# One decoder layer on one core: the transfers of the negated maxima move from SP's queue to ACT's, and the orders of all engines are new

## What was changed

The entry `d` leaves the list of SP and its code; it is now in the list of ACT, nearly always right behind the copy `Mc` whose result it sends, sometimes with one exponential or copy in between. The DMA itself is the same, and so is the semaphore on which `E` waits. In addition the lists of all five engines have a new order up to about the last group of self attention; from there on they are the same. The numbers of operations and of transfers don't change.

```diff
 ORDER_ACT = """
-qh:0 kh:0 qm:0 vc:0 km:0 qc:1 kc:1 vc:1 qc:2 kc:2 xkc:0 Mc:0:0 e:0:0:0 qc:3 e:0:0:1 kc:3 e:0:0:2 e:0:0:3 Mc:0:1 e:0:0:4 Mc:0:2 e:0:1:0
-e:0:1:1 e:0:1:2 e:0:1:3 e:0:1:4 e:0:2:0 e:0:2:1 t:0:s:0 e:0:2:2 Mc:0:3 e:0:2:3 e:0:2:4 Mc:1:0 e:0:3:0 e:0:3:1 e:0:3:2 e:0:3:3 e:0:3:4
...
+qh:0 kh:0 qm:0 vc:0 km:0 qc:1 kc:1 vc:1 kc:2 qc:2 Mc:0:0 d:0:0 xkc:0 e:0:0:0 qc:3 e:0:0:1 e:0:0:2 Mc:0:1 d:0:1 e:0:0:3 kc:3 e:0:0:4 e:0:1:0
+Mc:0:2 d:0:2 e:0:1:1 e:0:1:2 e:0:1:3 e:0:1:4 e:0:2:0 t:0:s:0 e:0:2:1 e:0:2:2 Mc:0:3 d:0:3 e:0:2:3 e:0:2:4 e:0:3:0 e:0:3:1 e:0:3:2 e:0:3:3
+Mc:1:0 d:1:0 Mc:1:1 e:0:3:4 d:1:1 t:0:s:1 vc:2 e:1:0:0 e:1:0:1 e:1:0:2 e:1:0:3 Oc:0:s e:1:0:4 Mc:1:2 d:1:2 e:1:1:0 e:1:1:1 e:1:1:2 e:1:1:3
...
 ORDER_SP = """
-fq:0:0 fk:0:0 fk:0:1 fq:0:2 fk:0:2 fq:0:1 consts rows fq:1:0 fk:1:0 fq:1:1 fk:1:1 fq:1:2 fk:1:2 tok:0 later d:0:0 fxk:0:1 xrows fxk:0:0
-clear:0 fxk:0:2 d:0:1 clear:1 d:0:2 clear:2 clear:3 clear:4 d:0:3 clear:5 d:1:0 clear:6 clear:7 fk:2:1 fq:2:0 fq:2:1 fq:2:2 fk:2:2 d:1:1
-fk:2:0 d:1:2 d:1:3 tok:1 d:2:0 fx:0:0 fx:0:1 fk:3:2 fx:0:2 fk:3:1 d:2:1 fq:3:1 fk:3:0 fq:3:0 fq:3:2 d:2:2 tok:2 d:2:3 xd:0:0 fx:1:0 xd:0:1
...
+fq:0:0 fk:0:0 fq:0:1 fk:0:1 fk:0:2 fq:0:2 consts rows fk:1:0 fq:1:0 fk:1:1 fq:1:1 fk:1:2 fq:1:2 xrows clear:0 later fxk:0:0 tok:0 clear:1
+fxk:0:1 fxk:0:2 clear:2 clear:3 clear:4 clear:5 clear:6 clear:7 fk:2:2 fk:2:0 fk:2:1 fq:2:2 fq:2:1 fq:2:0 tok:1 fx:0:0 fx:0:1 fx:0:2 fk:3:0
...
 ORDER_POOL = """
-q1:1 k1:1 q2:1 k2:1 q3:1 k3:1 q4:1 k4:1 s:0:0 xk1:0 xk2:0 xk3:0 q1:2 k1:2 q2:2 k2:2 q3:2 k3:2 q4:2 k4:2 s:0:1 xk4:0 s:0:2 s:0:3 s:1:0 s:1:1
...
+k1:1 q1:1 k2:1 q2:1 k3:1 q3:1 k4:1 q4:1 s:0:0 q1:2 k1:2 q2:2 xk1:0 q3:2 xk2:0 q4:2 s:0:1 k2:2 xk3:0 k3:2 xk4:0 k4:2 s:0:2 s:0:3 s:1:0 s:1:1
...
@@ block.sync
-                if name == "d":
-                    g = what[2]
-                    wait_read(sp, ("M", b, g))
-                    sp.dma_start(stack[b % 2][TOP::8, 0, 2 * g:2 * g + 2, :], nm_rows["s"][:, g, :]).then_inc(max_in["s"][g], 16)
@@ block.scalar
+                if name == "d":
+
+                    g = what[2]
+                    wait_read(act, ("M", b, g))
+                    act.dma_start(stack[b % 2][TOP::8, 0, 2 * g:2 * g + 2, :], nm_rows["s"][:, g, :]).then_inc(max_in["s"][g], 16)
```

More of the change, by code:

```diff
@@ L43 @@
 ORDER_PE = """
[L44 to L67, removed]
@@ L68 @@
-XU:3:1:1@1 XU:3:1:2@2 XM:3:0@M XE:3:0:0@0*13 X2:2@M XM:3:1@1 XE:3:0:1@2 XE:3:0:2@0 L:2@M XE:3:0:3@1 XV:3:0:0@O*7 XE:3:1:0@0 XV:3:0:1 XE:3:1:1@1
-XE:3:1:2@0 C:2@M XE:3:1:3@2 T:3:x:0@0 XV:3:1:0@O*2 XV:3:1:1 T:3:x:1@M*3 O:3:x@M P:3:x@M X2:3@M*10 L:3@M C:3@M*17
+q:0@M k:0@0 v:0@1 q:1@M k:1@0 q:2@M v:1@0 k:2@1 q:3@0 U:0:0:0@2 U:0:0:1@2 U:0:0:2@2 U:0:0:3@2 U:0:0:4@1 U:0:1:0@2 vx:0@M U:0:1:1@1 U:0:1:2@2
+M:0:0@M xk:0@M U:0:1:3@1 k:3@M U:0:1:4@2 E:0:0:0@1 U:0:2:0@2 E:0:0:1@1 U:0:2:1@0 E:0:0:2@2 U:0:2:2@1 PV:0:0:0@O M:0:1@0 U:0:2:3@2 E:0:0:3@0
@@ new lines @@
+U:0:2:4@1 U:0:3:0@2 E:0:0:4@0 PV:0:0:1 U:0:3:1@1 E:0:1:0@0 U:0:3:2@2 PV:0:0:2 M:0:2@M U:0:3:3@0 E:0:1:1@1 v:2@M U:0:3:4@2 E:0:1:2@1
+U:1:0:0@0 PV:0:1:0 E:0:1:3@1 U:1:0:1@2 E:0:1:4@0 U:1:0:2@1 PV:0:1:1 U:1:0:3@0 E:0:2:0@2 U:1:0:4@1 PV:0:1:2 E:0:2:1@0 U:1:1:0@2 E:0:2:2@1
+U:1:1:1@0 PV:0:2:0@O M:0:3@1 U:1:1:2@2 E:0:2:3@1 U:1:1:3@0 U:1:1:4@2 E:0:2:4@1 PV:0:2:1 E:0:3:0@0 PV:0:2:2 E:0:3:1@1 U:1:2:0@2 E:0:3:2@0
+U:1:2:1@1 E:0:3:3@2 PV:0:3:0 M:1:0@0 U:1:2:2@1 M:1:1@0 E:0:3:4@2 PV:0:3:1 U:1:2:3@0 PV:0:3:2 T:0:s:0@1 E:1:0:0@2 U:1:2:4@0 T:0:s:1@M
@@ new lines @@
+E:1:0:1@1 U:1:3:0@2 E:1:0:2@0 U:1:3:1@1 PV:1:0:0@O E:1:0:3@0 O:0:s@M U:1:3:2@2 E:1:0:4@1 U:1:3:3@0 M:1:2@M PV:1:0:1 E:1:1:0@1 U:1:3:4@2
+PV:1:0:2 E:1:1:1@0 U:2:0:0@1 P:0:s@M E:1:1:2@0 U:2:0:1@1 E:1:1:3@2 PV:1:1:0 E:1:1:4@0 M:1:3@M U:2:0:2@2 PV:1:1:1 E:1:2:0@0 U:2:0:3@1
+E:1:2:1@2 PV:1:1:2 U:2:0:4@0 X1:0@M U:2:1:0@2 PV:1:2:0@O E:1:2:2@0 xq:0@M E:1:2:3@1 U:2:1:1@0 E:1:2:4@2 T:1:s:0@M U:2:1:2@1 PV:1:2:1
+E:1:3:0@0 U:2:1:3@2 M:2:0@M E:1:3:1@1 PV:1:2:2 U:2:1:4@0 E:1:3:2@2 U:2:2:0@1 PV:1:3:0 E:1:3:3@0 U:2:2:1@2 v:3@M E:1:3:4@0 U:2:2:2@1
@@ new lines @@
+E:2:0:0@2 PV:1:3:1 XU:0:0:0@0 PV:1:3:2 M:2:1@1 U:2:2:3@2 E:2:0:1@0 U:2:2:4@1 T:1:s:1@M U:2:3:0@2 E:2:0:2@0 PV:2:0:0@O E:2:0:3@1 O:1:s@M
+XU:0:0:1@0 U:2:3:1@2 E:2:0:4@1 PV:2:0:1 U:2:3:2@0 M:2:2@M XU:0:0:2@1 E:2:1:0@2 P:1:s@M E:2:1:1@0 U:2:3:3@1 E:2:1:2@2 PV:2:0:2 E:2:1:3@0
+PV:2:1:0 U:2:3:4@2 XM:0:0@M E:2:1:4@0 PV:2:1:1 E:2:2:0@1 U:3:0:0@0 X1:1@M E:2:2:1@2 XU:0:1:0@1 PV:2:1:2 M:2:3@M XU:0:1:1@0 E:2:2:2@2
+U:3:0:1@1 xq:1@M U:3:0:2@0 E:2:2:3@2 U:3:0:3@1 PV:2:2:0@O XU:0:1:2@0 E:2:2:4@2 PV:2:2:1 E:2:3:0@1 XE:0:0:0@0 U:3:0:4@2 T:2:s:0@M E:2:3:1@1
@@ new lines @@
+PV:2:2:2 U:3:1:0@0 E:2:3:2@2 U:3:1:1@1 PV:2:3:0 E:2:3:3@0 XM:0:1@M U:3:1:2@2 E:2:3:4@1 XU:1:0:0@0 M:3:0@M PV:2:3:1 XE:0:0:1@1 U:3:1:3@2
+XE:0:0:2@0 PV:2:3:2 U:3:1:4@1 XE:0:0:3@2 U:3:2:0@0 T:2:s:1@M E:3:0:0@1 XU:1:0:1@2 XV:0:0:0@O M:3:1@0 U:3:2:1@1 XE:0:1:0@0 XV:0:0:1
+XU:1:0:2@2 O:2:s@M XE:0:1:1@0 U:3:2:2@1 XE:0:1:2@2 T:0:x:0@M U:3:2:3@0 XE:0:1:3@1 U:3:2:4@2 P:2:s@M E:3:0:1@1 XV:0:1:0@O E:3:0:2@0
+XU:1:1:0@1 E:3:0:3@2 XV:0:1:1 XM:1:0@M E:3:0:4@0 U:3:3:0@2 M:3:2@M U:3:3:1@1 PV:3:0:0@O U:3:3:2@0 E:3:1:0@2 PV:3:0:1 U:3:3:3@1 E:3:1:1@2
@@ new lines @@
+XE:1:0:0@0 T:0:x:1@M PV:3:0:2 XU:1:1:1@1 XE:1:0:1@2 O:0:x@M U:3:3:4@0 E:3:1:2@1 XE:1:0:2@2 P:0:x@M E:3:1:3@0 XE:1:0:3@1 E:3:1:4@2 PV:3:1:0
+XU:1:1:2@0 M:3:3@M E:3:2:0@1 PV:3:1:1 E:3:2:1@0 PV:3:1:2 E:3:2:2@1 X2:0@M XV:1:0:0@O XM:1:1@0 E:3:2:3@2 L:0@M X1:2@0 XV:1:0:1 xq:2@M
+E:3:2:4@0 T:1:x:0@1 E:3:3:0@2 PV:3:2:0@O E:3:3:1@0 XE:1:1:0@1 E:3:3:2@2 PV:3:2:1 C:0@M XE:1:1:1@0 E:3:3:3@1 PV:3:2:2 XE:1:1:2@2 PV:3:3:0
+E:3:3:4@0 T:3:s:0@M XE:1:1:3@1 XU:2:0:0@2 PV:3:3:1 XU:2:0:1@0 PV:3:3:2 XU:2:0:2@1 XU:2:1:0@2 XV:1:1:0@O XU:2:1:1@0 XV:1:1:1 XU:2:1:2@1
@@ new lines @@
+T:3:s:1@M T:1:x:1@0 XM:2:0@1 O:1:x@0 O:3:s@M P:1:x@0 XM:2:1@M P:3:s@1 XE:2:0:0@2 XE:2:0:1@0 XE:2:0:2@2 XE:2:0:3@0 X2:1@M*5 XV:2:0:0@O L:1@M
+X1:3@0 XE:2:1:0@1 XV:2:0:1 xq:3@M T:2:x:0@0 XE:2:1:1@1 XE:2:1:2@2 XE:2:1:3@0 C:1@M*4 XV:2:1:0@O*3 XV:2:1:1 T:2:x:1@M*3 XU:3:0:0@0*2 O:2:x@M
+XU:3:0:1@1 XU:3:0:2@2 XU:3:1:0@0 P:2:x@M XU:3:1:1@1 XU:3:1:2@2 XM:3:0@M XE:3:0:0@0*13 X2:2@M XM:3:1@1 XE:3:0:1@2 XE:3:0:2@0 L:2@M XE:3:0:3@1
+XV:3:0:0@O*7 XE:3:1:0@0 XV:3:0:1 XE:3:1:1@1 XE:3:1:2@0 C:2@M XE:3:1:3@2 T:3:x:0@0 XV:3:1:0@O*2 XV:3:1:1 T:3:x:1@M*3 O:3:x@M P:3:x@M X2:3@M*10 L:3@M
@@ L70 @@
+C:3@M*17
 """
 ORDER_ACT = """
-qh:0 kh:0 qm:0 vc:0 km:0 qc:1 kc:1 vc:1 qc:2 kc:2 xkc:0 Mc:0:0 e:0:0:0 qc:3 e:0:0:1 kc:3 e:0:0:2 e:0:0:3 Mc:0:1 e:0:0:4 Mc:0:2 e:0:1:0
-e:0:1:1 e:0:1:2 e:0:1:3 e:0:1:4 e:0:2:0 e:0:2:1 t:0:s:0 e:0:2:2 Mc:0:3 e:0:2:3 e:0:2:4 Mc:1:0 e:0:3:0 e:0:3:1 e:0:3:2 e:0:3:3 e:0:3:4
-e:1:0:0 e:1:0:1 t:0:s:1 vc:2 e:1:0:2 Mc:1:1 e:1:0:3 e:1:0:4 Mc:1:2 e:1:1:0 e:1:1:1 e:1:1:2 e:1:1:3 Oc:0:s e:1:1:4 e:1:2:0 e:1:2:1 t:1:s:0
-Mc:1:3 e:1:2:2 e:1:2:3 e:1:2:4 Mc:2:0 e:1:3:0 X1c:0 e:1:3:1 xqc:0 e:1:3:2 e:1:3:3 e:1:3:4 e:2:0:0 t:1:s:1 Mc:2:1 e:2:0:1 e:2:0:2 e:2:0:3
@@ L77 @@
[L77 to L80, removed]
@@ L81 @@
-e:3:3:1 xe:1:1:0 e:3:3:2 xe:1:1:1 e:3:3:3 xe:1:1:2 e:3:3:4 xe:1:1:3 t:3:s:1 t:1:x:1 XMc:2:0 Oc:1:x Oc:3:s XMc:2:1 xe:2:0:0 xe:2:0:1 xe:2:0:2
-xe:2:0:3 X2c:1 X1c:3 g:1 xe:2:1:0 t:2:x:0 xqc:3 xe:2:1:1 xe:2:1:2 xe:2:1:3 t:2:x:1 Oc:2:x XMc:3:0 xe:3:0:0 X2c:2 XMc:3:1 xe:3:0:1 xe:3:0:2
-g:2 xe:3:0:3 xe:3:1:0 t:3:x:0 xe:3:1:1 xe:3:1:2 xe:3:1:3 t:3:x:1 Oc:3:x X2c:3 g:3
+qh:0 kh:0 qm:0 vc:0 km:0 qc:1 kc:1 vc:1 kc:2 qc:2 Mc:0:0 d:0:0 xkc:0 e:0:0:0 qc:3 e:0:0:1 e:0:0:2 Mc:0:1 d:0:1 e:0:0:3 kc:3 e:0:0:4 e:0:1:0
@@ new lines @@
+Mc:0:2 d:0:2 e:0:1:1 e:0:1:2 e:0:1:3 e:0:1:4 e:0:2:0 t:0:s:0 e:0:2:1 e:0:2:2 Mc:0:3 d:0:3 e:0:2:3 e:0:2:4 e:0:3:0 e:0:3:1 e:0:3:2 e:0:3:3
+Mc:1:0 d:1:0 Mc:1:1 e:0:3:4 d:1:1 t:0:s:1 vc:2 e:1:0:0 e:1:0:1 e:1:0:2 e:1:0:3 Oc:0:s e:1:0:4 Mc:1:2 d:1:2 e:1:1:0 e:1:1:1 e:1:1:2 e:1:1:3
+e:1:1:4 Mc:1:3 d:1:3 e:1:2:0 e:1:2:1 t:1:s:0 X1c:0 e:1:2:2 xqc:0 e:1:2:3 e:1:2:4 e:1:3:0 Mc:2:0 e:1:3:1 d:2:0 e:1:3:2 e:1:3:3 e:1:3:4
+e:2:0:0 t:1:s:1 Mc:2:1 vc:3 e:2:0:1 d:2:1 e:2:0:2 e:2:0:3 Oc:1:s e:2:0:4 Mc:2:2 d:2:2 e:2:1:0 e:2:1:1 e:2:1:2 e:2:1:3 XMc:0:0 e:2:1:4
@@ new lines @@
+e:2:2:0 X1c:1 e:2:2:1 Mc:2:3 t:2:s:0 d:2:3 e:2:2:2 xqc:1 e:2:2:3 e:2:2:4 e:2:3:0 xe:0:0:0 e:2:3:1 e:2:3:2 e:2:3:3 XMc:0:1 e:2:3:4 Mc:3:0
+d:3:0 xe:0:0:1 xe:0:0:2 t:2:s:1 xe:0:0:3 e:3:0:0 Mc:3:1 d:3:1 xe:0:1:0 t:0:x:0 Oc:2:s xe:0:1:1 xe:0:1:2 xe:0:1:3 e:3:0:1 e:3:0:2 e:3:0:3
+XMc:1:0 t:0:x:1 e:3:0:4 Mc:3:2 d:3:2 e:3:1:0 e:3:1:1 xe:1:0:0 xe:1:0:1 Oc:0:x e:3:1:2 xe:1:0:2 e:3:1:3 xe:1:0:3 e:3:1:4 Mc:3:3 e:3:2:0 d:3:3
+t:3:s:0 e:3:2:1 X2c:0 e:3:2:2 XMc:1:1 e:3:2:3 X1c:2 g:0 t:1:x:0 xqc:2 e:3:2:4 e:3:3:0 e:3:3:1 xe:1:1:0 e:3:3:2 xe:1:1:1 e:3:3:3 xe:1:1:2
@@ L84 @@
+e:3:3:4 xe:1:1:3 t:3:s:1 t:1:x:1 XMc:2:0 Oc:1:x Oc:3:s XMc:2:1 xe:2:0:0 xe:2:0:1 xe:2:0:2 xe:2:0:3 X2c:1 X1c:3 g:1 xe:2:1:0 t:2:x:0 xqc:3
+xe:2:1:1 xe:2:1:2 xe:2:1:3 t:2:x:1 Oc:2:x XMc:3:0 xe:3:0:0 X2c:2 XMc:3:1 xe:3:0:1 xe:3:0:2 g:2 xe:3:0:3 xe:3:1:0 t:3:x:0 xe:3:1:1 xe:3:1:2
+xe:3:1:3 t:3:x:1 Oc:3:x X2c:3 g:3
 """
 ORDER_DVE = """
```

(2 more changed lines are left out.)

26 lines of the change are left out of this document (13 added, 13 removed).

## The program it belongs to

```python
x = layernorm(x + attn(x, W_qkv, W_o))                # 4 x 512 x 128, 16 heads of 8, ALiBi, causal
x = layernorm(x + xattn(x, ctx_1024, ctx_1024, ...))  # keys and values: 4 x 77 x 128
x = layernorm(x + moe(x, Wg, W1, b1, W2, b2))         # 8 experts, top 2, capacity 256

# attn: the part in which the change acts
scores = einsum('bhqd,bhkd->bhqk', q, k) * scale
scores = scores - slopes * rel
scores = where(causal_mask, finfo.min, scores)
weights = softmax(scores, axis=-1)
out = einsum('bhqk,bhkd->bhqd', weights, v)
```

## The kernel as it stood

| | |
|---|---|
| time, median of 3 runs | 336.56 us (332.16 to 340.95) |
| profiled execution, its own time | 331.73 us |
| span of that execution | 329.8 us |
| PE busy | 257.2 us (78%) |
| DVE busy | 217.0 us (66%) |
| ACT busy | 166.6 us (51%) |
| POOL busy | 133.2 us (40%) |

### Profiler output for the unedited kernel

The page is one execution under the profiler, slowest core; times in us unless marked ns, Lnnn a source line. Parts: engine busy times, 40 slices in busy tenths (PEclk is TensorE's granted clock), DMA queues, the critical chain, the costliest instruction groups (busy, mean ns, idle before and its releaser), DMA issues.

```text
span 329.8 us, 7921 instructions
## 1 busy us (share of the span) xinstructions
PE 257.2 (78%) x3121; PEld 147.7 (45%) x3121; DVE 217.0 (66%) x550; ACT 166.6 (51%) x246; POOL 133.2 (40%) x229
## 2 busy tenths in 40 slices
...
GB/s 174 230 204 235 126 128 67 74 132 121 2 42 125 168 60 10 139 202 86 58 38 121 130 123 135 95 45 55 1 33 34 13 8 129 18 41 40 43 245 127
DMA packets 32020, 31.79 MB, mean 96 GB/s; under 512 B 8537, under 2 KB 26506, under 8 KB 31728
## 3 DMA queue, kind: packets, MB, share of 16 engines
...
## 4 chain that ended last, share of the span: by engine, by line
PE 58%; DVE 12%; issue 8%; DMA 7%; POOL 5%; ACT 4%; SPq 3%; POOLq 0%; ACTq 0%; DVEq 0%
PE p_d L481 27%; PE p_out L481 17%; PE p_m L481 10%; POOL slots_d L1140 3%; SPq L387 3%; DMA w_qkv<-in_w_qkv_t 2%; ACT probs L752 2%; DVE negmax L958 1%; DMA slots_d<-pay,slot 1%; PE p_m L622 1%; DVE pay L1016 1%; DVE fin_stats L1046 1%; DMA stack<-parts_k 1%; DMA probs_x<-y_d 1%; PE p_m L630 1%
## 5 line engine op out<-in xcount | busy, mean ns | idle before, releaser
L752 ACT ACTIVATE probs<-p_d 128x1024 f32<-128x1024 f32 x80 | 80.3, 1026 | 27.1 <-PE p_d L481 26.8
L481 PE MATMUL p_d<-stack 64*128 64x384 bf16 (+3 forms) x512 | 67.5, 306 | 11.0 <-DVE negmax L958 3.4
L481 PE MATMUL p_d<-c_bf 64*128 64x128 bf16 (+2 forms) x1057 | 66.8, 215 | 11.5 <-DMA slots_d<-pay,slot 11.5
L481 PEld LDWEIGHTS p_d<-c_bf 64*128 64x128 bf16 (+1 forms) x1057 | 50.3, 97 | 30.8 <-issue 17.2
L958 DVE TENSOR_REDUCE negmax<-p_d 128x2 f32<-128x1024 f32 x32 | 38.8, 1223 | 13.2 <-PE p_d L481 12.7
L1140 POOL DMA_INDIRECT slots_d<-pay,slot x32 | 31.7, 991 | 38.0 <-DVE slot L926 19.5
L481 PE MATMUL p_out<-probs,v_s 128*32 128x256 f32 (+3 forms) x512 | 44.4, 442 | 0.0
L481 PEld LDWEIGHTS p_d<-stack 64*128 64x128 bf16 x512 | 25.3, 95 | 41.2 <-issue 12.1
L763 ACT ACTIVATE probs_x<-p_d 77x1024 f32<-77x1024 f32 x32 | 31.5, 1022 | 8.4 <-PE p_d L481 8.1
L960 DVE TENSOR_REDUCE negmax<-p_d 128x2 f32<-128x768 f32 x32 | 30.5, 954 | 5.9 <-PE p_d L481 5.5
L804 ACT ACTIVATE probs<-p_d,b 128x256 f32<-128x256 f32 x32 | 13.2, 471 | 36.7 <-PE p_d L481 36.7
...
## 6 DMA issues: line engine op xcount, KB each, us to landing
...
```

What stands on the lines that cost most here:

```text
L481: return nc.tensor.matmul(dst, lhs, rhs, start=start, stop=stop)
L752: nc.scalar.activation(probs["s"][:, g % 2, u, :], two_banks(("E", b, g, u))[:].rearrange("p e n -> p (e n)"), ACT.Exp, scale=SCALE).then_ ...
```

## Timing with the edit

New time over old: 1.017, so slower.

The changed kernel took 338.49 us (median of 4 runs, 336.23 to 340.12) against 335.15 us (332.16 to 340.95) for the kernel before: a ratio of 1.017, 95% interval 1.012 to 1.022. Run again on another occasion it took 337.12 us against 332.44 us, ratio 1.013, interval 1.009 to 1.017. It is slower. The profiled execution took 336.93 us with a span of 334.9 us, 5.1 us more than before.

What follows compares the result with a forecast made beforehand. TensorE was taken to bound the kernel from about 20 to 180 us; minus 1 to 3 us and plus 1 to 3 us on 336.56 us, less one microsecond, gave 335.5 us, 8 times in 10 between 330 and 341 us.

Steps and rivals of the forecast that it cites:

- TensorE bounds the kernel where the change acts: From about 20 to 180 us TensorE was taken as the bound, busy 19.07 to 19.96 us in three 20 us stretches.
- A better order takes back 1 to 3 us in the first 40 us, where the first transfers stood behind long issue work in SP's queue: Mostly before 40 us: a better order recovers little more than TensorE's 5.8 us idle time there, estimated gain 1 to 3 us.
- ACT's sixteen issues cost 1 to 3 us, most likely from 80 us on: From 80 us on: a tenth to a third of 9.0 us of ACT issue time reaches TensorE, costing 1 to 3 us.
- The routing, the experts and the end give nothing: After the changed part: routing, experts and end are left as they were, so no gain was forecast there.
- The way to the slow side that I named: Most of ACT's 9.0 us of issues delays exponentials where TensorE has no slack; new order wins nothing: about 344 us.

## Afterwards

### Why the prediction was wrong

The prediction said 335.5 us, a microsecond faster than before, out of a gain of 1 to 3 us in the first 40 us and a cost of 1 to 3 us from ACT's new issues. The kernel became slower by 1.7% (interval 1.2 to 2.2%). The number stood on 336.56 us, the median of three executions; larger sets later put the kernel before at 332.12 to 332.93 us. That 338.49 us still lies between the 330 and 341 us that I named is owed to the width of that range, not to the mechanism.

**The main cause.** The loss came with the new orders, which held TensorE up early and let its clock fall, and not with ACT's new issues. With the new orders and the transfers back in SP's list the kernel took 1.026 times the time before (interval 1.010 to 1.042); with the old orders, the transfers on ACT and SP's waits for their copies kept, it took 1.008 times that time (1.000 to 1.016). These intervals still touch, but the traces part clearly: with the new orders the clock falls again at 36.8 us, with the old ones it stays up from 33 us to 220 us. In the profiled executions the changed kernel loses 5.1 us, 4.7 of them before the last exponential of self attention (186.81 against 182.08 us), and 3.1 of those before 47 us. There TensorE idled 3.06 us between 34 and 39 us instead of 1.86 us, and its clock, back at 2.4 GHz since 31 us, fell to 1.2 GHz again for 6.8 us. Filling these gaps with matmuls that nothing reads kept the clock up. The scores behind the gaps started no earlier, and yet the first reduction of the maxima of sequence 0, group 3, came at 44.1 us instead of 46.3 (43.2 before): 2.2 of the 3.1 us are the half clock, 0.9 the rest. Shorter gaps kept the clock up as well: with SP's fills held back until the first transfer had landed, and the projection q of sequence 3 taken out of the PSUM buffer that the scores needed, TensorE idled 2.54 us there, that reduction again came at 44.1 us, and the last exponential 3.1 us earlier than in the changed kernel. About another 1 us came from one entry of SP's list, the second transfer of the cross maxima behind the expert weights: moved ahead of them, TensorE's wait of 0.91 us for it went, and the way from that reduction to the last exponential took 139.3 us instead of 140.5. In the whole time the intervals overlap (ratio 1.011 against 1.013 and 1.017); with SP's fills held back as well, the same move took the ratio from 1.021 to 1.010, with intervals apart.

**"TensorE bounds the kernel where the change acts": right.** It is busy for 18.6 to 20.0 us in each 20 us from 40 to 180 us, before and after.

**"A better order takes back 1 to 3 us in the first 40 us, where the first transfers stood behind long issue work in SP's queue": this step failed.** It had no row behind it. The first transfer was issued at 33.24 us, when its copy had ended at 33.21 us, and landed in 1.8 us; the next two, at 42.83 and 46.14 us, also went out within 0.03 us of their copies. There was nothing to win there from another queue. On ACT it was issued at 31.4 us and landed after 4.1 us, at 35.5 us against 35.0 before, since SP's constant rows now ran beside it. The idle time from 20 to 40 us grew from 5.8 to 7.15 us, and the price of idle time is not its length alone, for the clock can go with it. In the terms of the sum, the gain of 1 to 3 us was a loss of 3.1 us.

**"ACT's sixteen issues cost 1 to 3 us, most likely from 80 us on": right in size and place for the old orders, and not seen in the new ones.** With the old orders, the issues on ACT and SP's waits kept, TensorE's matmuls waited 3.5 us for exponentials instead of 1.3, and from 86 us on the kernel lost 2.1 us on the kernel before. At the last exponential only 0.9 us of that was left, because SP, relieved of the issues, had sent parts of k earlier, and a wait of 1.4 us at 81 us went; the prediction had no term for that. In the changed kernel TensorE's weight loads waited 9.8 us for exponentials instead of 11.2.

**"The routing, the experts and the end give nothing": right for the profiled pair.** From the last exponential on it takes 147.7 us before and 148.1 us after.

**The way to the slow side that I named** (issues that hold up exponentials, 344 us) is not what happened. The old orders with the transfers on ACT took 344.46 us, but through transfers that landed 6.9 and 6.0 us after their issue: without the transfers in its list SP no longer waited between seven large clears. (The trace is of the fastest execution, 338.21 us; what the other five lost beyond that it doesn't show.) With those waits put back, and still no transfer on SP, the ratio fell from 1.035 to 1.008. I had looked at what the moved instruction costs in its new queue, and not at what its wait had done in the old one. The Trainium skill says in "DMA: Bandwidth & Descriptors", section "Issuing engines are not separate DMA queues", that transfers of all issuing engines run on the same 16 DMA engines and interleave. The trace agrees: the transfer of 6.9 us was issued from ACT, the clears from SP.

**What stays open.** The three altered kernels whose clock did not fall a second time before 60 us (old orders with the issues on ACT and SP's waits kept; new orders with the gaps filled; new orders with fills held back and the buffer freed) all spent more time at half clock between 190 and 305 us of their profiled execution, 30.7 to 37.5 us against 17.1 us before, and their ratios are 1.008, 1.016 and 1.019: the 3 us did not show in the whole time. The mean granted clock of every execution narrows this. Five executions of the last two of these kernels had a mean clock of 0.923 to 0.929 and took 334.70 to 336.50 us. Of the kernel before, 21 executions at 0.922 to 0.927 took 330.30 to 332.44 us; of the changed kernel the best six of ten, at 0.918 or 0.919, took 334.91 to 337.32 us. So even with a clock no lower than before the altered new orders stayed about 4 us slower than the kernel before, and the falls of the clock are only a part of the loss in the whole time; where the rest lies in such an execution no trace shows. Whether the later falls follow from the earlier speed, from where these kernels stand when they reach the routing, or from chance, these runs don't say either. So the stretch at half clock is shown as the cause of 2.2 us in its stage of the profiled executions, and its removal not as a mend that makes the kernel faster. Nor was it tried whether the kernel before gets slower when a gap is put into it at 37 us.
